# Last phase of a fused transformer block: GpSimd's additions to the residual in eighths, and the order in which the query, key and value weights are rounded

## The diff under test

Each of GpSimd's three additions per batch is issued as eight instructions of 128 columns, two halves for each of four token tiles; the semaphores are raised at the same points of the work as before (`bout_added` now by each of the eight, and waited for at 8 per batch). The six pieces of the q/k/v weights are numbered so that queries come first, then keys, then values. ScalarE and VectorE round the two query pieces, then handle the transposed activations, then round the other four, and TensorE waits for query, key and value pieces in turn.

```diff
         def piece(i):
-            return i // 3, slice(i % 3 * N, (i % 3 + 1) * N)
+            return i % C, slice(i // C * N, (i // C + 1) * N)
...
+                halves = (slice(0, P), slice(P, D))
...
                 def add_bout(b):
                     pool.wait_ge(xh2_ready, b + 1)
-                    Q.tensor_tensor(own(b), own(b), mid_dim(bout[:, :], J), ALU.add).then_inc(bout_added, 1)
+                    for t in range(b * J, (b + 1) * J):
+                        for half in halves:
+                            Q.tensor_tensor(y_all[:, t, half], y_all[:, t, half], bout[:, half], ALU.add).then_inc(bout_added, 1)
...
-                        st.link(Q.tensor_tensor(own(b - 1), own(b - 1), mid_dim(bf2[:, :], J), ALU.add))
+                        for j in range(J):
+                            for half in halves:
+                                last = Q.tensor_tensor(y_all[:, (b - 1) * J + j, half], y_all[:, (b - 1) * J + j, half], bf2[:, half], ALU.add)
+                        st.link(last)
                         pool.wait_ge(x_in, 16 * b)
-                        Q.tensor_tensor(own(b - 1), own(b - 1), ost[:, :, :], ALU.add).then_inc(res_ready, 1)
+                        for j in range(J):
+                            for half in halves:
+                                last = Q.tensor_tensor(y_all[:, (b - 1) * J + j, half], y_all[:, (b - 1) * J + j, half], ost[:, j, half], ALU.add)
+                        last.then_inc(res_ready, 1)
...
-                for i in range(PIECES):
-                    c, part = piece(i)
-                    A(Wqh[:, c, part], Wqkv[:, c, part], ACT.Copy).then_inc(qkv_first, 1)
+                def round_weights(first, end):
+                    for i in range(first, end):
+                        c, part = piece(i)
+                        A(Wqh[:, c, part], Wqkv[:, c, part], ACT.Copy).then_inc(qkv_first, 1)
+
+                round_weights(0, C)
                 for kind, n in shares(-1, 0):
                     if (kind, n) == ("qk", 0):
+                        round_weights(C, PIECES)
                         act.wait_ge(qkv_low, PIECES)
...
                         if n == 0:
                             pe.wait_ge(xT2_ready, C * (b + 2))
-                            pe.wait_ge(qkv_low, PIECES)
+                        if b < 0:
+                            pe.wait_ge(qkv_low, C if n < HP else 2 * C)
...
                     elif kind == "v" or kind == "vl":
+                        if b < 0:
+                            pe.wait_ge(qkv_low, PIECES)
...
-                            ve.wait_ge(bout_added, b)
+                            ve.wait_ge(bout_added, 2 * J * b)
...
-                for i in range(PIECES):
-                    c, part = piece(i)
-                    ve.wait_ge(qkv_first, i + 1)
-                    V.tensor_tensor(Wql[:, c, part], Wqkv[:, c, part], Wqh[:, c, part], ALU.subtract).then_inc(qkv_low, 1)
+                def low_weights(first, end):
+                    for i in range(first, end):
+                        c, part = piece(i)
+                        ve.wait_ge(qkv_first, i + 1)
+                        V.tensor_tensor(Wql[:, c, part], Wqkv[:, c, part], Wqh[:, c, part], ALU.subtract).then_inc(qkv_low, 1)
+
+                low_weights(0, C)
                 for c in range(C):
                     share("t2", -1, c)
+                low_weights(C, PIECES)
                 differences(0)
```

More of the change, by code:

```diff
@@ L1909, in wait_freed @@
             eng.wait_ge(freed[w % 2], w // 2 + 1)
-        def own(b):
-            return y_all[:, b * J:(b + 1) * J, :]
         with nc.Block() as block:
```

## The program it belongs to

```python
def _L1_attn_ref(x, ...):
    ...
    x = x + bk_features @ w_bk + b_bk
    xn2 = layernorm(x, ln2_g, ln2_b)
    qkv = (xn2 @ w_qkv + b_qkv).reshape(b, n, 3, H, HD)
    q, k, v = (qkv[:, :, 0], qkv[:, :, 1], qkv[:, :, 2])
    heb = hebbian_scan(q, k, v, gamma)        # decayed causal linear attention
    x = x + heb @ w_out + b_out
    xn3 = layernorm(x, ln3_g, ln3_b)
    x = x + jax.nn.gelu(xn3 @ w_ff1 + b_ff1) @ w_ff2 + b_ff2
    return x
...
    x = x + _L1_attn_ref(xn, ...) + _L1_ffn_ref(xn, ...)   # the second is the top-2 experts
```

## Where the time went without the edit

| | |
|---|---|
| median of 3 runs (lowest, highest) | 2154.94 us (2153.08, 2154.98) |
| profiled execution: time, span | 2149.58 us, 2147.8 us |
| busy, whole span: TensorE / VectorE / ScalarE / GpSimd | 91% / 62% / 37% / 19% |
| mean granted TensorE clock, share of full speed | 0.942 |
| last phase, from ScalarE's first weight rounding to the end | 1489.81 to 2147.8 us |
| six roundings of weights (`Wqh`, ScalarE) | from 1489.81, 3.23 us |
| first q/k product of the phase (`WB<-xT2h,Wqh`, TensorE) | at 1496.52 us |
| 8 additions each of `b_out`, `b_ff2`, `ost` (GpSimd), mean of one | 2.4, 2.37, 2.6 us |
| the first expert sum of batch 3 (`y_all<-gt,weight`, VectorE, 4 instructions) | from 1753.05, 1.66 us |

### Its profile

One profiled execution on the slowest core, in us unless ns is written; L12 is line 12 of the kernel. 1 busy time (PEld: TensorE's weight loads), 2 busy tenths in 40 slices (PEclk: granted clock), 3 DMA queues, 4 the chain that ended last, 5 costly groups with the idle time before them and its releaser, 6 DMA issues. The chain is left out here.

```text
span 2147.8 us, 28361 instructions
## 1 busy us (share of the span) xinstructions
PE 1954.3 (91%) x9056; PEld 1149.0 (53%) x9056; DVE 1326.5 (62%) x4014; ACT 787.8 (37%) x1425; POOL 411.5 (19%) x387
## 2 busy tenths in 40 slices
PE   7878999999999999866499999998899999999997
PEld 6734444444444444436255556665456656656656
DVE  6544655646465656673788888873665565565353
ACT  5023444445445444531233333333333333333322
POOL 2120000000000000422422221122231332232121
PEclk9688999999999999975599999999999999999998
DMA  9163232322323231328211111112001010010010
GB/s 311 65 184 104 73 109 64 117 84 95 93 93 109 77 120 31 87 96 313 91 53 45 45 45 45 49 47 65 16 15 35 20 44 25 20 45 20 20 40 30
DMA packets 108496, 163.44 MB, mean 76 GB/s; under 512 B 21304, under 2 KB 69400, under 8 KB 108232
## 3 DMA queue, kind: packets, MB, share of 16 engines
q1 hardware_dynamic: 90040, 114.50, 16.7%
q0 software_dynamic: 14096, 43.01, 6.6%
q10 hardware_dynamic: 4224, 4.19, 0.7%
HBM read 108.14 MB, written 52.97 MB: 75 GB/s over the span
## 5 line engine op out<-in xcount | busy, mean ns | idle before, releaser
L1030 DVE TENSOR_REDUCE nm<-MX 128x2 f32<-128x1024 f32 x256 | 312.8, 1222 | 278.5 <-PE MX L913 278.0
L829 ACT ACTIVATE PT<-EX 128x512 f32<-128x512 f32 x512 | 277.7, 597 | 93.2 <-PE EX L901 90.6
L1673 PE MATMUL gp<-gate,xT 128*128 x568 | 258.5, 598 | 0.7 <-ACT xT L1619 0.6
L2210 DVE TENSOR_TENSOR pm<-S,wd 128x512 f32<-128x512 f32 (+3 forms) x256 | 113.6, 485 | 116.6 <-PE S L2083 116.4
L1673 PEld LDWEIGHTS gp<-gate,xT 128*128 128x128 f32 x568 | 103.5, 192 | 104.8 <-issue 104.8
L901 PEld LDWEIGHTS EX<-Qs,Ks 50*128 50x128 f32 x512 | 48.3, 185 | 180.5 <-issue 88.2
L926 PE MATMUL AV<-PT,V 128*32 128x512 f32 x1024 | 137.6, 609 | 0.8 <-ACT OT L864 0.6
L901 PE MATMUL EX<-Qs,Ks 50*128 50x512 f32 x512 | 129.4, 502 | 9.0 <-ACT PT L829 4.6
L1681 PE MATMUL yp<-lin,hidT 128*128 x568 | 134.5, 380 | 1.8 <-ACT hidT L1636 1.8
L913 PE MATMUL MX<-Ks,Qs 48*128 48x512 f32 x512 | 116.8, 451 | 18.0 <-DVE nm L1030 17.8
L1594 POOL DMA_INDIRECT xt<-scratch_xs,token_of x71 | 71.6, 1009 | 313.5 <-PE txp L1658 309.9
(11 more groups left out here) (395 smaller groups left out, 3438.9 us busy)
## 6 DMA issues: line engine op xcount, KB each, us to landing
W<-in_W POOLq DMA_DIRECT2D x16, 1024.0 KB, 7.1
scratch_parts<-parts SPq DMA_DIRECT2D x32, 512.0 KB, 3.8
Qs<-scratch_parts SPq DMA_DIRECT2D x192, 64.0 KB, 2.2
Ks<-scratch_parts SPq DMA_DIRECT2D x192, 64.0 KB, 2.2
scratch_ys<-ysb SPq DMA_DIRECT2D x71, 128.0 KB, 1.7
gate<-in_gate SPq DMA_DIRECT2D x16, 512.0 KB, 11.9
x_all<-in_x SPq DMA_DIRECT2D x8, 512.0 KB, 8.5
Wt<-in_Wt SPq DMA_DIRECT2D x8, 512.0 KB, 6.2
```

Of the source, the lines that this page charges most:

```text
L829: A(PT[:, t % 2, 2 * p + e, :], EX[:, (4 * t + 2 * p + e) % 3, :], ACT.Exp).then_inc(e_done, 1)
L1030: v.tensor_reduce(nm[:, g % 2, :, s], MX[:, :, :], AX.X, ALU.max, negate=True).then_inc(max_taken, 1)
L1673: mm = M(gp[:, g, :], xT[:, c, :], gate[:, c, ds(e, 1), g * HID:(g + 1) * HID].squeeze(1), start=(c == 0), stop=(c == C - 1))
L2210: V.tensor_tensor(pm[:, t % 2, e, 0:n], S[:, (2 * t + e) % 3, 0:n], weights(b, c), ALU.mult).then_inc(p_ready, 1)
```

## On the chip

Run time went down by 0.72%.

The changed kernel takes 2138.81 us (median of 6 runs, 2137.34 to 2144.03) against 2154.76 us for the kernel before (6 runs, 2153.08 to 2158.27): a ratio of 0.9928, with a 95% interval of 0.9915 to 0.9941, or about 16 us less.

The account below looks back on a forecast made before the run. TensorE was taken to set the last phase's pace, standing still for VectorE once per batch. Batches 12 + 7.5 - 6 = 13.5 us plus 1 us at the start, together about 14 us: 2141 us, range 2132 to 2150.

Parts of the forecast that it names:

- The engines take turns by whole instructions: Feed-forward input's low part: VectorE and GpSimd appear to alternate whole instructions; a 0.68 us subtraction takes up to 2.83 us.
- strongest way to the other side: GpSimd's close pieces leave VectorE no turn for 7.4 us; TensorE stands 2.4 us longer in seven batches: 2172 us; slower: 0.05.
- TensorE's wait falls from 2.49 to about 0.5 us: Before the next score product's mask: the subtraction pair takes about 2 us, saving 2 us in each of six batches.
- The clock gives back 1.5 us in each batch where it fell: Scores and six products after TensorE's wait: the lowered clock's cost of about 1.5 us is regained in five batches.
- About 1 us is given back at the expert sums: Residual ready near 1752.7 us, expert sums wanted at 1751.0: VectorE waits, losing about 1 us per batch.
- Sum of the six batches: Last phase, six batches: 12 us from waits plus 7.5 from the clock minus 6 given back, 13.5 us gained.
- The start, from the first weight rounding to the first output projection: Start of the last phase: queries about 2 us earlier, next normalization about 1 us later, so 1 us gained.
- The first query product: At the start, queries begin about 2 us earlier, as four of six roundings (3.23 us in all) move behind them.
- The longer b_out addition: At the start, GpSimd's b_out additions in pieces delay the next normalization by about 1 us.

## Afterwards

### Why the prediction was right, and which terms were mis-sized

**The main cause.** The kernel is faster because GpSimd's additions of 1024 columns, 2.4 to 2.7 us each, no longer hold up two VectorE subtractions (the low part of the feed-forward input), behind which VectorE prepares what TensorE's next score product waits for. With the additions cut to eighths of 128 columns and nothing else changed, a later batch (each of batches 3 to 6, from its first output projection product to the next one's) fell from 78.54 to 75.87 us and the last phase by 12.7 us. With the additions of `b_ff2` and of the residual done on 4 columns only, the rest left out of the output, the two subtractions took 1.41 us in place of 3.98 us and a batch took 74.45 us. The new order of the weight roundings alone gave 3.3 us, 3.15 us of it before the first output projection. Both together gave 17.0 us in the profiled last phase and 16 us in the medians (2154.76 to 2138.81 us). The forecast's terms add up to 14.5 us; it said about 14 us and 2141 us.

**One sum for all runs.** A later batch is the 74.45 us with additions of 4 columns, plus TensorE's waits and what the lower clock costs, plus 0.05 to 0.12 us:

| b_ff2 and residual additions | two subtractions | wait ahead of scores | wait for first hidden part | lower clock | later batch |
|---|---|---|---|---|---|
| on 4 columns only | 1.41 | 0 | 0 | - | 74.45 |
| eighths of 128 columns (the change) | 1.82 | 0.32 | 0.78, and 0.26 in the products behind it | - | 75.87 |
| b_ff2 in eighths, residual whole | 1.82 | 0.33 | 0 | - | 74.90 |
| quarters of 256 columns | 2.08 | 0.59 | 0 | - | 75.10 |
| halves of 512 columns | 3.03 | 1.52 | 0 | - | 76.04 |
| whole (before) | 3.98 | 2.49 | 0 | 1.55 | 78.54 |

**The engines take turns by whole instructions.** Right. The forecast read it from one coincidence: the second subtraction of 2.83 us ended just after GpSimd's addition did. With eighths the longest of all 16 subtractions is 0.96 us, and the pair grows with the length of GpSimd's piece (the table's second column). The Trainium skill, SBUF — State Buffer, section "SBUF: two separate sides", calls the port pair that the two engines share "an **exclusive lock**, not a bandwidth split", held for the whole instruction, for VectorE operations with two SBUF inputs among others. The trace agrees: the score-times-decay product, one input of which lies in PSUM, took 1.29 us for two beside GpSimd's pieces in the changed kernel, and 1.29 us in the kernel before, where GpSimd stood idle beside it. The forecast's strongest way to the other side, that pieces in close order would leave VectorE no turn, did not come about (2172 us, by its sum): no subtraction took over 0.96 us, 0.28 us more than the shortest of the kernel before (0.68 us), and some of GpSimd's pieces waited in turn (up to 0.91 us in place of 0.45 us).

**TensorE's wait falls from 2.49 to about 0.5 us.** It fell to 0.32 us.

**The clock gives back 1.5 us in each batch where it fell.** Right: from the end of the scores to the end of the six products behind them 2.77 us passed and now 1.59 us, and the scores took 1.50 and now 1.13 us, 1.55 us together. The granted clock over batch 3 rose from 0.98 to 1.00.

**About 1 us is given back at the expert sums.** Right in kind and size for batches 2 to 6. Sixteen pieces with the subtractions between them took 7.7 us from first to last (8.4 us forecast), VectorE waited 1.36 us for them, and TensorE 0.78 us for the first hidden part, and the twelve products behind that wait held up the end for 1.70 us and not 1.44 us, 0.26 us more. With the residual's addition whole, which ends 1 us sooner, TensorE's wait is gone and the batch takes 74.90 us.

**Sum of the six batches.** Forecast 13.5 us, measured 13.9 us, and part of that closeness is luck. Batch 7 was counted like the others, at 2 + 1.5 - 1 us, and gained 2.15 us otherwise: its wait fell only from 2.33 to 1.68 us, the clock gave back 1.3 us, and nothing was given back at the expert sums. GpSimd starts earlier there, and VectorE's other work sets most of the wait: 1.50 us of it were left with the additions on 4 columns.

**The start, from the first weight rounding to the first output projection, was mis-sized: 1 us forecast, 2.9 us measured.** The first query product came 2.08 us sooner after the first rounding (4.63 and not 6.71 us), as forecast, and the first value product 1.96 us sooner (27.80 and not 29.76 us). The longer b_out addition cost less than the 1 us set for it: the value products behind the normalization came 0.7 us later with eighths than with the weights reordered alone, and by the first output projection only 0.2 us of it was left. The rest is the clock, which the sum had left out: the twelve value products and the scores after them ran at the lower level of 1.2 GHz for longer in the kernel before (5.49 and 1.42 us) than after (4.85 and 1.11 us), 0.95 us. Two small terms were missing too: batch 1 gained 0.7 us, as its wait ahead of the scores fell from 0.77 to 0.11 us, and the last stretch lost 0.5 us, where the last batch's expert sums now wait 2.42 us for the residual. That wait does not fix the loss: with the same 2.42 us, the kernel with the eighths alone lost 1.9 us there. What makes the rest is open.

### What to carry to other kernels

When a VectorE instruction with two SBUF operands is two or three times as long as its fellows, look at what GpSimd was doing: if the end of one follows the end of the other, cut GpSimd's instruction. Cut only as far as the wait asks: each cut adds about 0.14 us to GpSimd's chain, and where a consumer waits for the end of that chain, 256 columns did better than 128 (75.10 against 75.87 us a batch). Check the first and last batches by themselves: leaving the residual's addition whole saved 1 us in each of batches 2 to 6, and batches 1 and 7 took it all back (1.7 and 3.1 us).

### What the runs showed of the hardware

- GpSimd's additions and VectorE's subtractions alternated, one instruction each: with sixteen GpSimd pieces of 0.45 us in close order, no subtraction of VectorE took over 0.96 us and no piece over 0.91 us.
- A cut of GpSimd's [128 x 1024] fp32 addition into eighths makes 2.37 us into 3.36 us (8 x 0.45 us, overlapped a little) where no subtraction comes between; into quarters 2.78 us, into halves 2.5 us. The Trainium skill, GPSIMD Engine Reference, section "Elementwise — side-by-side cycle accounting", has 4497 ns for an fp32 addition of 2048 columns. The 2370 ns for 1024 here are close to half of that, 5% above it.
- The fall of TensorE's clock is not settled by the length of its wait alone. In the kernel before it fell in batches 3 to 6 after waits of 2.49 us, but not in batch 2 after one of 2.48 us; in batch 7 it fell after 2.33 us in the kernel before and did not with pieces of 256 columns, after the same 2.33 us. All these waits are the ones ahead of the scores that follow the two subtractions; after waits of 1.74 us or less there it did not fall in any kernel here. What else decides it stays open.
- The unchanged phases ahead of the change vary by 10 us from profile to profile, while the later batches of one kernel agree within 0.06 us. A gain of 3 us in one phase is plain in that phase's marks (3.26 us with the weights reordered alone), while the medians of 10 and 15 runs of the whole kernel leave it open (ratio 0.9985, 0.9969 to 1.0001).
